# A macaron block on one core: the expert slots' pipeline one stage deeper, eight biases by a product

**Trace summary.** The page is one execution under the profiler, slowest core; times in us unless marked ns, Lnnn a source line. Parts: engine busy times, 40 slices in busy tenths (PEclk is TensorE's granted clock), DMA queues, the critical chain, the costliest instruction groups (busy, mean ns, idle before and its releaser), DMA issues.

```text
span 901.3 us, 22271 instructions
## 1 busy us (share of the span) xinstructions
PE 661.2 (73%) x5304; PEld 380.3 (42%) x5304; DVE 654.8 (73%) x2161; ACT 497.3 (55%) x1012; POOL 364.2 (40%) x513
## 2 busy tenths in 40 slices
PE   2220677999999917778898898877576989999920
PEld 2220344566666603223344343334343655666610
DVE  5888367777878764688688678747267876888758
ACT  2625565777777624257645636452455776777700
POOL 2776335775645504201201223334434773555520
PEclk9999999999999956899998999989799999999975
DMA  9876634775655363622311225436522554434258
GB/s 301 333 266 246 227 121 164 263 234 152 163 136 139 77 198 105 220 78 77 100 28 37 88 66 168 152 98 254 211 74 91 186 174 116 114 106 108 62 172 295
DMA packets 120850, 139.66 MB, mean 155 GB/s; under 512 B 46204, under 2 KB 102517, under 8 KB 120600
## 3 DMA queue, kind: packets, MB, share of 16 engines
q1 hardware_dynamic: 107000, 103.61, 37.2%
q0 software_dynamic: 13728, 34.64, 10.9%
HBM read 72.57 MB, written 63.46 MB: 151 GB/s over the span
## 4 chain that ended last, share of the span: by engine, by line
PE 46%; DVE 22%; issue 10%; ACT 9%; DMA 8%; SPq 2%; POOL 1%; ACTq 1%; POOLq 1%; DVEq 0%
PE banks L621 15%; PE banks L641 7%; DMA arena<-b_rows 3%; PE banks L630 3%; PE banks L1599 3%; PE banks L1711 3%; PE banks L1669 3%; ACT w2s L1870 2%; PE banks L1645 2%; DVE w1s L862 2%; DVE pbh L2029 2%; DVE X L1122 2%; PE banks L559 2%; PE banks L1622 2%; DVE X L1971 2%
## 5 line engine op out<-in xcount | busy, mean ns | idle before, releaser
L507 POOL DMA_INDIRECT y_rows<-y,goal x158 | 161.0, 1019 | 206.1 <-ACT y L748 99.1
L621 PE MATMUL banks<-w1s,rT 128*128 x684 | 173.9, 392 | 0.0
L2029 DVE CUSTOM_DVE_ANT_0 pbh<-banks,maskq 128x128 bf16<-128x128 f32 (+3 forms) x256 | 113.0, 487 | 42.4 <-PE banks L1622 34.7
L1870 ACT ACTIVATE w2s<-banks 128x1024 f32<-128x1024 f32 (+3 forms) x128 | 89.7, 701 | 95.9 <-PE banks L1653 94.7
L762 ACT ACTIVATE banks<-arena 128x512 f32 x158 | 95.0, 601 | 78.2 <-DVE pbh L1057 49.0
L641 PE MATMUL banks<-w2s,hsT 128*128 x948 | 130.2, 274 | 4.8 <-DVE hsT L1079 4.8
L1072 DVE TENSOR_TENSOR hsT<-pbh,hsT 128x256 f16<-128x256 f32 x158 | 67.4, 427 | 56.4 <-ACT hsT L741 45.7
L1057 DVE TENSOR_SCALAR pbh<-banks 128x256 f32<-128x256 f32 x158 | 66.7, 422 | 50.7 <-ACT pbh L734 46.1
L481 POOL DMA_INDIRECT x_rows<-row,row_to x80 | 85.0, 1063 | 43.7 <-DVE row_to L957 23.8
L641 PEld LDWEIGHTS banks<-w2s,hsT 128*128 128x128 f16 x948 | 86.0, 98 | 24.2 <-issue 8.6
L621 PEld LDWEIGHTS banks<-w1s,rT 128*128 128x128 f16 x684 | 63.4, 101 | 57.8 <-issue 6.9
(11 more groups left out here) (285 smaller groups left out, 1136.2 us busy)
## 6 DMA issues: line engine op xcount, KB each, us to landing
row<-x_rows SPq DMA_DIRECT2D x81, 136.0 KB
arena<-in_w SPq DMA_DIRECT2D x16, 512.0 KB, 6.8
w1s<-y_rows SPq DMA_DIRECT2D x16, 512.0 KB, 5.0
arena<-y_rows SPq DMA_DIRECT2D x16, 512.0 KB, 7.9
arena<-b_rows SPq DMA_DIRECT2D x10, 768.0 KB, 10.5
qk_split<-w1s SPq DMA_DIRECT2D x48, 128.0 KB
arena<-qk_split SPq DMA_DIRECT2D x64, 96.0 KB, 2.3
w_lent<-w1s SPq DMA_DIRECT2D x10, 512.0 KB
```

The source lines that it names most:

```text
L507: pool.indirect_dma_start(y_rows[m], bass.IndirectOffsetOnAxis(ap=goal[:, n % NG, :], axis=0), y[:, n % NY, :], None, bounds_check=K * T - ...
L621: mm = pe.matmul(o, left[:, 2 * r + k, :], w1s[:, bass.ds(e, 1), k, w, :], start=False, stop=(k == HC - 1 and w == 1), skip_group_check=True)
L1870: act.activation(probs[j][:, 2 * pl:2 * pl + 2, :], banks[:, 2:4, 0:SEQ - j * P], ACT.Exp, scale=0.25).then_inc(s("exp"), 1)
L2029: dve.tensor_tensor_reduce(junk[:, (n * U + j) % 3, 0:W], query_bank[(n * U + j) % 3][:, 0:W], maskq[:, SEQ - W:], 1.0, -3e38, ALU.add, AL ...
```

**Timings so far.**

| | us |
|---|---|
| runs | 905.62, 902.07, 904.92 |
| median | 904.92 |
| profiled execution, its time | 902.99 |
| profiled execution, its span | 901.3 |
| PE busy | 661.2 (73%) |
| DVE busy | 654.8 (73%) |
| ACT busy | 497.3 (55%) |
| POOL busy | 364.2 (40%) |
| mean granted PE clock | 0.933 |

**Task.**

```
x = x + 0.5 * ffn(layernorm(x))
x = x + attention(layernorm(x))          # 16 heads of 16, causal, ALiBi
x = x + 0.5 * ffn(layernorm(x))

ffn(x): t = x * rsqrt(mean(x*x)+eps) * norm_w
        logits = t @ gate_w.T + gate_b;  top 4 of 16 experts, softmax over the 4
        h = t @ w1[e] + b1[e];  a = min(h[::2], 7), b = clip(h[1::2], -7, 7)
        y = (a * sigmoid(1.702 a) * (b + 1)) @ w2[e] + b2[e]
        x + sum of gate * y
```

**Patch.**

1. `up` of slots 0 to 7 of each mixture (`BY_PRODUCT` = 8) starts its bank with a product that brings the bias: `pick`, a 96-row selector of the expert, times `b1_parts`, b1 in three float16 parts. ACT makes no bias copy for them, and the `banks_written` products go. `b1_parts` is made in the prologue of m = 0 by three ACT copies and two DVE subtractions; b1 is loaded to three places; POOL makes `pick`.
2. The six bias broadcasts follow the row loads of slots 1 to 6 in both mixtures; `middle` issues none.
3. In step s PE now does `down(s-3)` and `turn_h(s-2)`; DVE does `h_lo(s-1)`, `hT_out(s-2)`, `y_out(s-3)`; the loop has one step more.
4. `AHEAD` = 5. The first mixture's last four scatters ahead of the loop come after the first five goals.
5. Side pieces in more and other steps (`when`), table 1 before the ranking; `slot_table` in four parts.
6. In the second mixture the rows of slots from 33 on begin at buffer 4, not 0. Slot 35 is still the first loaded by a transposing DMA.

```diff
-            AHEAD = 3
+            AHEAD = 5
-            when = {"centre": (0, 3), "turn_u": (1, 4), "make_gates": (2, 5), "choose": 6, "mark": 7, "exps": 8, "rank": 8,
-                  "table": (9, 10), "table_out": 11, "last_table": (12, 13), "last_table_out": 14, "gates_out": 15,
-                  "by_expert": 16, "scatter": 9, "bias": 22, "pads": 18, "clear": 26, "make": 40}
+            when = {"centre": (0, 3), "turn_u": (1, 5), "make_gates": (3, 7), "choose": 8, "mark": (9, 10), "exps": 10,
+                    "rank": 11, "table": (1, 2, 4, 6), "table_out": 8, "last_table": (12, 13, 14, 15),
+                    "last_table_out": 17, "gates_out": 16, "by_expert": 18, "bias": 24, "pads": 18, "clear": 26,
+                    "make": 40}
...
-                    return (t - AHEAD_OF_LAST) % NX
+                    return (t - AHEAD_OF_LAST + 4 * (n // SLOTS)) % NX
...
-                    sp.wait_ge(ev("bias_stored"), 16)
-                    for r in range(GROUPS):
-                        load_up_bias(r)
...
                     load_rows(n, place_of(n))
+                    if 1 <= t < 1 + GROUPS:
+                        if n == 1:
+                            sp.wait_ge(ev("bias_stored"), 16)
+                        load_up_bias(t - 1)
...
-                    for i in range(LAST_ROUTED * TPB):
+                    for i in range(LAST_ROUTED * TPB - 1):
                         scatter(i)
                 for n in range(FIRST, FIRST + AHEAD):
                     goals_of(n)
+                if m == 0:
+                    scatter(LAST_ROUTED * TPB - 1)
...
-                    pe.wait_ge(each("up_bias"), n + 1)
+                    o = bank[2 + n % 2][:, :]
+                    if n - FIRST < BY_PRODUCT:
+                        if n >= 2:
+                            pe.wait_ge(each("p"), n - 1)
+                            pe.wait_ge(each("b"), n - 1)
+                        pe.matmul(o, pick[0:96, bass.ds(e, 1)].broadcast_to([96, P]), b1_parts[0:96, :],
+                                  start=True, stop=False, skip_group_check=True)
+                    else:
+                        pe.wait_ge(each("up_bias"), biases_in(n))
...
-                    if FIRST <= s - 2:
-                        down(s - 2, held[s - 2])
-                    if FIRST <= s - 1 < LAST:
-                        turn_h(s - 1)
+                    if FIRST <= s - 3:
+                        down(s - 3, held[s - 3])
+                    if FIRST <= s - 2 < LAST:
+                        turn_h(s - 2)
...
                     if FIRST <= s - 1 < LAST:
-                        hT_out(s - 1)
-                    if s >= FIRST + 2 and not by_act(s - 2):
-                        y_out(s - 2)
+                        h_lo(s - 1)
+                    if FIRST <= s - 2 < LAST:
+                        hT_out(s - 2)
+                    if s >= FIRST + 3 and not by_act(s - 3):
+                        y_out(s - 3)
                     if bias_at(s) is not None:
                         residual(bias_at(s))
-                    if s < LAST:
-                        h_lo(s)
...
+                            dve.wait_ge(ev("b1_parts"), 1)
+                            dve.tensor_tensor(bias_raw[0:64, 0:2 * INNER], bias_raw[0:64, 0:2 * INNER],
+                                              b1_parts[0:64, :], ALU.subtract).then_inc(ev("b1_parts"), 1)
...
-                        load_up_bias(sp)
```

More of the change, by code:

```diff
@@ L170, in slot_table @@
                 dve.tensor_scalar(slot[:, 1:2], slot[:, 1:2], E - 1.0, None, ALU.min).then_inc(route("slot"), 1)
[L171 to L176, removed]
+            if part == 3 and not last:
+                step(dve.tensor_tensor(skipped[:, :], tiles[:, :], end[:, :], ALU.subtract))
+                step(dve.tensor_scalar(skipped[:, :], skipped[:, :], float(TAKEN[q + 1] - TAKEN[q]), 0.0,
+                                       ALU.add, ALU.max))
+                step(dve.tensor_tensor(skipped[:, :], skipped[:, :], tiles[:, :], ALU.min))
+                step(dve.tensor_tensor(done[:, :], done[:, :], skipped[:, :], ALU.add))
         def slot_table_out(dve, q, turned):
@@ L682, in tensor @@
                     pe.wait_ge(sem("mid_x"), NT)
-                for o in (2, 3):
-                    pe.matmul(bank[o], ones16[:, :], ones16[:, :].unsqueeze(1).broadcast_to([P, 4, P]),
-                              start=True, stop=True).then_inc(each("banks_written"), 1)
+                if m == 0:
+                    pe.wait_ge(ev("b1_parts"), 5)
                 held = {FIRST: expert(FIRST)}
@@ L688, in tensor @@
                 turn_rows(FIRST + 1)
-                for s in range(FIRST, LAST + 2):
+                for s in range(FIRST, LAST + 3):
                     t = s - FIRST
@@ L776, in late_uT_out, with late_row_hi @@
                     act.sem_inc(side_freed, 1)
-                def late_row_hi(pair):
-                    for t in range(2):
-                        i = LAST_ROUTED * TPB + 2 * pair + t
-                        act.wait_ge(route("u"), m * NT + i + 1)
-                        act.wait_ge(scattered[i % NR], (m * NT + i) // NR * K * 16)
-                        if m == 1:
-                            act.wait_ge(each("turned"), turned_upto(FIRST + i % TPB))
-                            act.wait_ge(each("goal"), FIRST + i % TPB + 1)
-                        act.activation(row16[:, i % NR, 0:H], late_u[:, t, :], ACT.Copy, scale=scale16[:, i:i + 1])\
-                           .then_inc(route("row_hi"), 1)
+                def late_row_hi(pair, t):
+                    i = LAST_ROUTED * TPB + 2 * pair + t
+                    act.wait_ge(route("u"), m * NT + i + 1)
+                    act.wait_ge(scattered[i % NR], (m * NT + i) // NR * K * 16)
+                    if m == 1:
+                        act.wait_ge(each("turned"), turned_upto(FIRST + i % TPB))
+                        act.wait_ge(each("goal"), FIRST + i % TPB + 1)
+                    act.activation(row16[:, i % NR, 0:H], late_u[:, t, :], ACT.Copy, scale=scale16[:, i:i + 1])\
+                       .then_inc(route("row_hi"), 1)
                 def exps_of(g):
@@ L826, in scalar @@
                 act.preload_act_table_set("gelu_apprx_sigmoid_and_others")
[L827 to L829 removed]
+                held = {}
                 rows_out(FIRST)
                 rows_out(FIRST + 1)
[L832 removed]
+                for s in range(FIRST, LAST + 3):
                     t = s - FIRST
@@ L843, in scalar @@
                         late_uT_out(when["turn_u"].index(t))
-                        late_row_hi(when["turn_u"].index(t))
+                    for later in range(2):
+                        if t - later in when["turn_u"]:
+                            late_row_hi(when["turn_u"].index(t - later), later)
                     if t == when["exps"]:
@@ L1154, in vector @@
                         if g == 1:
-                            slot_table(dve, step, 0, 0)
-                            slot_table(dve, step, 0, 1)
+                            for part in range(4):
+                                slot_table(dve, step, 0, part)
                             dve.wait_ge(ev("slot_turned"), 1)
```

113 lines of the change are left out of this document (66 added, 47 removed).

**Effect.** New time over old: 0.9601, so faster.

The changed kernel takes **867.36 us** (median of 865.67, 863.98, 869.05, 874.42) against 904.89 for the kernel before (four runs): ratio **0.9601**, 95% interval 0.9535 to 0.9667. The profiled execution took 865.67 us with a span of 863.9. The forecast was 864, range 851 to 882.

A forecast was written before the change was run, and what follows sets the result against it. Late slots were taken as PE-bound, early slots as PE and DVE waiting for each other, heads as waiting for bias broadcasts. Terms -8.2 - 10.4 - 14 - 7.5 = -40.1 on 902.99 gave 862.9, put at 864, range 851 to 882.

The forecast's parts named there:

- First product of mixture 1: Start of mixture 1: without the wait for bias broadcasts the first product starts at 87.8 against 97.94, 10.1 us gained.
- Row load 4: Head of mixture 1: slot 4's row load waits for goal 0 behind POOL's scatters and stalls PE 2 us.
- Rival 4: Heads: broadcasts only moved, rows 4 to 8 and slot 8's copy wait, 10 of 18.6 us gained: 873; chance 0.12.
- Head of mixture 2: Start of mixture 2: first product at 631.4, after ACT's table load and row copy, against 641.77: -10.4 us.
- 13 early slots: Early stretch beside the last batch's routing: deeper stages and finer side pieces give 44 of 51 us, -7 per mixture.
- rival 2: 13-slot stretches reach their floor of 39 us and middle stretches PE's busy time: 853; chance 0.10.
- Middle stretch, mixture 1: 16 middle slots of mixture 1: 43 us against 40.6 busy, -1.5 us as goals run five slots ahead.
- Middle stretch, mixture 2: 16 middle slots of mixture 2: new buffer order removes slot 33's stall and small waits, 48 to 42 us, -6.
- Drain: End of each mixture: one step more, but the last product 0.87 us sooner on full PE; 0 to -0.9, taken as 0.
- Rival 3: Deeper pipeline closes a ring between ACT's h_hi and PE's turning of h; every slot grows, 910 at 0.3 us; chance 0.04.
- Rival 5: Step 10: ACT's 3 us table-load piece delays gelu and bias copy, PE stands for it in each mixture: 870; chance 0.05.
- The page's dearer block: Step 10 table loads: a drain of about 1380 ns per switch would make ACT's block 5.7 us, the time some 870.

The follow-up runs named there:

- product-undone: Changed kernel with all slots' biases by ACT copies and the six broadcasts ahead of the row loads again: 886.61 us, ratio 0.9804 to the kernel before.
- buffer undone: Changed kernel with only the buffer order undone, so the second mixture's rows from slot 33 begin at buffer 0 again: 867.79 us.
- pad first: Changed kernel with SP writing the last pad before its wait for the late batch's last scatters: 866.15 us.
- goals sooner: Changed kernel with the first mixture's first goals made after 40 scatters instead of 44: 867.07 us.
- drain turned: Changed kernel with PE, after the last slot, turning h of slot s-2 ahead of the down product of slot s-3: 867.73 us.
- side pieces coarse: Changed kernel with the routing's side pieces at the steps and in the sizes of before: 877.38 us.
- the pairs: Changed kernel, h turned first in drain, last pad before scatter wait, first goals after 40 scatters, late batch's last four scatters two at a time: 858.8 us.

**Why the prediction came out near, step by step.**

Total: -37.4 us between the profiled executions against -40.1 forecast, and the median 3.4 over the 864. The main mechanisms held: no wait for broadcasts, and none on mask, table or centring. But several terms were mis-sized. By the steadier measures above, the 13-slot stretches gave some 6 us more than forecast, and the heads, the middle stretches and the drains some 2, 4 and 4 less. That the sum is off by only 2.7 is in part luck.

- *First product of mixture 1*, -10.1 forecast, -10.5 measured (97.94 to 87.46). Right, and the product-undone run takes it back.
- *Row load 4*, +2 forecast. Slots 0 to 3 show +4.0 in this execution and +1.3 and +1.8 in buffer undone and pad first, whose code is the same there. Slots 0 to 16 repeat: 50.89 here, 47.75 in the kernel with the goals sooner, so late rows cost 3.1. The goals came a little sooner than said (92.67), the load was issued at 93.09, but was used 5.07 us later and not 2.1; the same load took 3.37 us with the drain turned and 4.06 with the buffer undone. The DMA share between 90.2 and 102 us is 0.97 with 339 GB/s. The load of slot 33 that I had priced it by had a share near 0.5 beside it. The Trainium skill, page "DMA: Bandwidth & Descriptors", section "Latency and other measured facts", ties the fixed cost of a transfer to the load on the memory and to HBM's access latency, 0.2 us on average and 2 at high load; the trace agrees in direction (2.2 us in a stretch with a share of 0.60, 5.07 with 0.97). The page's two figures are an estimated 1.8 us apart and the two loads 2.9, so more than latency may be in it. Rival 4 may be true in part: broadcasts of 0.79 MB are issued between the rows there, though ACT never waited for a bias. No run took them away and left the rest.
- *Head of mixture 2*, -10.4 forecast. From table load to first product it is -9.6 (12.38 to 2.74): the copy of the rows starts behind the load, and transposes of slot 1 and the bias product come ahead of the first product, 1.45 us from the copy's start at 616.37 to 617.82 and not 0.7. "Between" shows only -6.3, as the drain of mixture 1 lies in it (+2.0); the rest is attention, and "between" moves by up to 4 us from kernel to kernel.
- *13 early slots*, -7 each forecast, -10.5 measured in the second mixture. In the first, the -10.7 of "3-16" is too good, as the late rows fell before slot 3; slots 0 to 16 are 6.8 shorter, and with the 3.1 of the late rows added that makes about -9.9, an estimate. This is the largest miss. The time came to rival 2's figure, 39, but neither engine is full there: PE is busy 35.74 and DVE 33.07 of 39.00 us. The step that failed is "Both floors are near 39; two engines equally full that feed each other in every slot don't reach it": both floors were too high. DVE's 37.0 was not what the new stretch carries: table pieces moved to steps 1 and 2, and cut at the same slots DVE is busy 33.07 us where it was 35.98. PE's 38.4 was 37.5 and 0.9 for the bias products; cut at the same slots it had 36.3 before, at a granted clock of 0.97, and now has 35.74 at 1.00. With PE at 35.74 and 3.2 us of waits the stretch is 39. Depth and side pieces both matter, which the prediction had as one term: undone one at a time they cost 4.2 and 5.9 in the second mixture (of 10.5) and 3.9 and 4.2 over slots 0 to 16 of the first. No kernel has both undone, so whether one needs the other is open.
- *Middle stretch, mixture 1*, -1.5 forecast, +0.4 measured (a wrong sign), and +1.5 and +2.6 with the buffer undone and the drain turned. POOL, an engine that I had not priced, is the likely cause: a slot has one scatter of y and one of x_rows, 0.98 us each with 0.30 and 0.16 of issue, and a goal of 0.23, so some 2.65 us a slot, twelve slots in a row, against PE's 2.4.

```profile
152.80 0.98 POOL L526 DMA_INDIRECT y_rows<-y,goal  x1 [0.30 <-issue]
...
154.14 0.98 POOL L498 DMA_INDIRECT x_rows<-row,row_to  x1 [0.16 <-issue]
```

Goals, and so row loads, come late; PE waited for rows 2.4 us in five pieces. The lead of five slots covers most: with three the kernel takes 3.9 us more. But POOL works at the same pace in the second mixture, where PE waits for no row before that of slot 33. So its pace alone doesn't make the waits; the DMA share, 0.76 in the first and 0.60 in the second, may add to it, which no run separates.
- *Middle stretch, mixture 2*, -6 forecast, -4.2 measured. The prediction read the stall before rightly: the last pad had gone out at 738.48 (one takes 2.6 to land in the changed kernel), and SP issued the load at 743.46 right behind a goal.

```profile
738.48 0.35 SPq L376 DMA_DIRECT2D x_rows<-pad  x1
...
743.05 0.19 POOL L491 COPY goal<-row 128x1 uint32 x1
```

The wrong step was that the stall then goes: it went only from 3.90 to 3.22. Behind the goal stood another chain: last scatter of the late batch, SP writes the last pad (3.27 us after the scatter's start), the pad lands (2.60), row load (2.22). The prediction had named that pad for the first mixture alone. Nor is the new order of buffers what freed the load: undone alone it costs nothing, with the lead of five; and with the new order and a lead of three the load still goes out behind the pad (708.65 and 711.22) and not behind a goal. So either of the two frees it of the goal. Of the 4.2 us, 2.1 came at this slot (7.93 to 5.79): 0.7 by the shorter wait, 1.5 because PE's clock did not fall after it, which the prediction had half seen and put at 0.8; 2.0 came from the other slots.
- *Drain*, 0 to -0.9 forecast, +2.0 each measured: the other wrong sign. I reasoned from a full PE; after the last gelu PE is empty, the work is a serial round of 1.65 us, and one stage more is one round more. Turning h first gives 1.55 of it back.
- *Rival 3*, the ring, did not occur: 46 late slots in 109.4 and 108.6 us, before 110.1 and 108.7.
- *Rival 5*, the table loads, was true in place and had little weight in the total: 3 us exposed at slot 11, gone when the loads go, worth 1.8 us on slots 0 to 16 of the first mixture and 2.4 on the stretch of the second, but 0.6 on the kernel. "A slot of cover nearly hides it" did not hold. The page's dearer block was not there, as the rows in the last section show.

What stays open: why the first mixture's slots 16 to 32 vary between 41.6 and 47.0 us over kernels that differ elsewhere; busy DMA queues (a share of 0.76 in the changed kernel) and late rows are there, but no run took that traffic away.

**What to carry to other kernels.**

When stages are made deeper, price fill and drain by the serial chain of an empty pipeline, not by the full engine's rate. When a stall is to go, follow it back through every engine's program order to its first cause (here scatter, pad, load) before crediting an edit that frees one of several things it waits for; and an edit that gains nothing alone may gain in company, so compare by the stretch it touches and test the sum. Where two neighbouring stretches scatter against each other from kernel to kernel, compare them as one. Recount an engine's work inside the new stretch before calling its old busy time a floor.

**What the hardware showed.**

- *A stall can cost 1.4 to 1.8 times its length.* At slot 33 of the second mixture waits of 2.99 and 3.22 us were followed by products at full clock (1.46 us for six). Waits of 3.26, 3.59 and 4.30 us were followed by products of 2.68, 2.77 and 2.43 us, a granted clock of 0.50 over 5 us in the second of them (1.2 GHz), and slots of 7.51, 8.46 and 8.55 us instead of 5.6 to 5.8. The slots' excess over 2.4 us is 5.1, 6.1 and 6.2. The length of the wait alone doesn't decide: with the side pieces coarse 3.19 us at this place were followed by a granted clock of 0.50 over 5 us (a slot of 8.07), and in the first mixture of the pad-first kernel 2.79 us by 0.63 over 3.9 us, while in the first mixture with the buffer undone 3.42 us were followed by full clock:

```profile
183.53 0.40 PE L578 MATMUL banks<-ident,row 128*128 128x128 f16 x4 [3.42 <-DMA row<-x_rows]
...
184.64 1.46 PE L647 MATMUL banks<-w1s,rT 128*128 x6
```

So the "about 3.3 us" in the expectation for the pairs is no limit that holds elsewhere. This hides small gains: two single edits that saved 3 us in place had lost most of it so by the end.
- *Table loads stop ACT for their own time only.* Timeline of the changed kernel, ACT, step 10:

```profile
124.46 1.28 ACT L879 ACT_TABLE_LOAD   x1
...
125.75 0.26 ACT L811 ACTIVATE dense<-dense 128x64 f32<-128x64 f32 x1
...
126.13 1.28 ACT L881 ACT_TABLE_LOAD   x1
...
127.42 0.42 ACT L766 ACTIVATE hsT<-pbh 128x256 f16<-128x256 f32 x1
...
128.75 0.38 PE L578 MATMUL banks<-ident,oT 128*128 128x128 f16 x4 [1.42 <-ACT rT L752]
```

The next activation follows 0.01 us after each load, 2.96 us for the whole piece. By the Trainium skill, page "ScalarE: Activation LUTs", section "What ACT_TABLE_LOAD costs", a load of about 1283 ns is joined by a drain of about 1380 ns; the load's own time agrees, the drain is in neither place.
- *POOL's indirect scatters are dear in series*: mostly 0.98 us busy (up to 1.43) and 0.16 to 0.30 until the next, so two and a goal in a slot are 2.65 us, more than the 2.4 that PE needs for a whole slot.
